# Token stage of a graph and expert network kernel: blocks of 2, 5 and six times 7 tiles, expert weights loaded by SyncE, padding rows by plain transfers

### What is the reference?

```python
edge_index = jnp.stack([src, dst])
xn = _layernorm(x, axis=-1)
x = x + _L0_gnn_ref(xn, edge_index, W, a_l, a_r) + _L0_mix_ref(xn[None], Wqkv, Wout, bout)[0]
x = x + _L0_ffn_ref(_layernorm(x, axis=-1)[None], gamma, beta, Wr, br, W1, b1, W2, b2)[0]

def _L0_ffn_ref(x, gamma, beta, Wr, br, W1, b1, W2, b2):
    xn = (x - mu) * jax.lax.rsqrt(var + EPS) * gamma + beta
    logits = jnp.einsum('bsd,de->bse', xn, Wr) + br
    top_vals, top_idx = jax.lax.top_k(logits, K)          # K = 2 of E = 8
    w = jax.nn.softmax(top_vals, axis=-1)
    for e in range(E):
        h = jax.nn.gelu(jnp.einsum('bsd,dh->bsh', xn, W1[e]) + b1[e], approximate=False)
        y_e = jnp.einsum('bsh,hd->bsd', h, W2[e]) + b2[e]
        y = y + y_e * w_full[..., e, None]
    return y
```

### What was edited?

The blocks now have 2, 5 and six times 7 tiles, so there are eight. Every buffer keeps room for seven tiles, and every operation on a block is cut to the block's own tiles; what of the diff is only this is left out below. SyncE, not ScalarE, loads the expert weights: behind the base load of each block from the second on it issues those of one or two experts. The padding rows are written by SyncE, with one plain transfer for each expert to the row read from padi, instead of by GpSimd with indirect stores. The combine stage keeps its seven blocks of seven.

```diff
@@ -46,6 +46,7 @@
 LAG = 3
 AHEAD = 6
 BLOCKS = 7
+TOKENS = (2, 5, 7, 7, 7, 7, 7, 7)
...
-        T = NB // BLOCKS
+        T = max(TOKENS)
+        first_of = [sum(TOKENS[:m]) for m in range(len(TOKENS) + 1)]
+        BLOCKS = len(TOKENS)
...
+        def block_of(i):
+
+            m = max(m for m in range(BLOCKS) if first_of[m] <= i)
+            return m, i - first_of[m]
 
         def row(i):
             return g.acc[:, i, :].rearrange("p (h f) -> p h f", f=HW)[:, :, 0:GF]
@@ -1260,9 +1268,19 @@
             for m in range(BLOCKS):
                 if m >= 2:
                     sp.wait_ge(norm_ready, m - 1)
-                sp.dma_start(base[:, m % 2, :, :], g.base_d[m * T * 128:(m + 1) * T * 128, :].rearrange("(t p) f -> p t f", p=128)).then_inc(base_in[m % 2], 16)
+                sp.dma_start(base[:, m % 2, 0:TOKENS[m], :], g.base_d[first_of[m] * 128:first_of[m + 1] * 128, :].rearrange("(t p) f -> p t f", p=128)).then_inc(base_in[m % 2], 16)
                 if m == 0:
                     sp.dma_start(brbc[:, :], g.brx_d.partition_broadcast(128)).then_inc(br_in, 16)
+                if m >= 1:
+                    for e in range(NE * (m - 1) // (BLOCKS - 1), NE * m // (BLOCKS - 1)):
+                        sp.dma_start(g.w1s[:, e, :, :], g.w1g_d[e].rearrange("(k p) h -> p k h", p=128)).then_inc(g.late_in, 16)
+                        sp.dma_start(g.w2s[:, e, :, :], g.w2[e].rearrange("(k p) h -> p k h", p=128)).then_inc(g.late_in, 16)
+            sp.wait_ge(pad_ready, 1)
+            for e in range(NE):
+                at = sp.value_load(padi[0:1, e:e + 1], min_val=0, max_val=NE * CAP - 128)
+                sp.dma_start(g.xs_d[ds(at, 128), :], zrow[:, :]).then_inc(pad_out, 16)
+            sp.wait_ge(g.late_in, 16 * (2 + 2 * NE))
+            sp.wait_ge(pad_out, 16 * NE)
 
         @block.gpsimd
         def _(pool):
@@ -1270,35 +1288,30 @@
                 k = m % 3
                 after(pool, g, pos_ready, m + 1)
                 for s in range(2):
-                    for c in range(T):
-                        n = 128 if m * T + c < NB - 1 else last_rows
+                    for c in range(TOKENS[m]):
+                        n = 128 if first_of[m] + c < NB - 1 else last_rows
                         pool.indirect_dma_start(g.xs_d, bass.IndirectOffsetOnAxis(ap=posi[0:n, k, s, c:c + 1], axis=0),
                                                 xf[0:n, k, c, :], None).then_inc(sent[k], 16)
-            pool.wait_ge(pad_ready, 1)
-            for e in range(NE):
-                pool.indirect_dma_start(g.xs_d, bass.IndirectOffsetOnAxis(ap=padi[:, e:e + 1], axis=0), zrow[:, :], None).then_inc(pad_out, 16)
             for k in range(3):
-                pool.wait_ge(sent[k], 16 * 2 * T * len(range(k, BLOCKS, 3)))
-            pool.wait_ge(pad_out, 16 * NE)
+                pool.wait_ge(sent[k], 16 * 2 * sum(TOKENS[k::3]))
 
         @block.scalar
         def _(act):
             def deviation(m):
                 act.wait_ge(var2_ready, m + 1)
-                act.activation(std2[:, m % 2, :], var2[:, m % 2, :], ACT.Sqrt).then_inc(std2_ready, 1)
+                act.activation(std2[:, m % 2, 0:TOKENS[m]], var2[:, m % 2, 0:TOKENS[m]], ACT.Sqrt).then_inc(std2_ready, 1)
 
             def normalise(m):
                 k = m % 3
                 act.wait_ge(norm_ready, m + 1)
                 if m >= 3:
-                    act.wait_ge(sent[k], 16 * 2 * T * (m // 3))
-                for c in range(T):
-                    act.activation(xf[:, k, c, 0:D].rearrange("p (h f) -> p h f", f=GF), row(m * T + c), ACT.Identity,
+                    act.wait_ge(sent[k], 16 * 2 * sum(TOKENS[k:m:3]))
+                for c in range(TOKENS[m]):
+                    act.activation(xf[:, k, c, 0:D].rearrange("p (h f) -> p h f", f=GF), row(first_of[m] + c), ACT.Identity,
                                    bias=shift[:, m % 2, c:c + 1], scale=r12[:, m % 2, c:c + 1]).then_inc(xf_ready, 1)
 
             def turned(m):
-                for c in range(T):
-                    i = m * T + c
+                for i in range(first_of[m], first_of[m + 1]):
                     act.wait_ge(xft_ready, i + 1)
                     if i >= 2:
                         act.wait_ge(lg_ready, i - 1)
@@ -1306,11 +1319,8 @@
 
             def exponential(m):
                 act.wait_ge(diff_ready, m + 1)
-                act.activation(el[:, :], dl[:, :], ACT.Exp).then_inc(el_ready, 1)
-
-            for e in range(NE):
-                act.dma_start(g.w1s[:, e, :, :], g.w1g_d[e].rearrange("(k p) h -> p k h", p=128)).then_inc(g.late_in, 16)
-                act.dma_start(g.w2s[:, e, :, :], g.w2[e].rearrange("(k p) h -> p k h", p=128)).then_inc(g.late_in, 16)
+                act.activation(el[:, 0:TOKENS[m]], dl[:, 0:TOKENS[m]], ACT.Exp).then_inc(el_ready, 1)
+
             for m in range(BLOCKS):
                 if m >= 1:
                     turned(m - 1)
@@ -1320,7 +1330,6 @@
                 normalise(m)
             turned(BLOCKS - 1)
             exponential(BLOCKS - 1)
-            act.wait_ge(g.late_in, 16 * (2 + 2 * NE))
...
             def residual(m):
                 k = m % 2
-                s4 = g.acc[:, m * T:(m + 1) * T, :].rearrange("p t (h f) -> p t h f", f=HW)
-                link(v.tensor_scalar(den[:, :, :], s4[:, :, :, GF], 1e-16, None, ALU.max))
-                link(v.reciprocal(rden[:, :, :], den[:, :, :]))
+                n = TOKENS[m]
+                s4 = g.acc[:, first_of[m]:first_of[m + 1], :].rearrange("p t (h f) -> p t h f", f=HW)
+                link(v.tensor_scalar(den[:, 0:n, :], s4[:, :, :, GF], 1e-16, None, ALU.max))
+                link(v.reciprocal(rden[:, 0:n, :], den[:, 0:n, :]))
                 x = heads(m)[:, :, 0:GF]
-                link(v.tensor_tensor(x, x, bc(rden[:, :, :].rearrange("p t h -> p (t h)").unsqueeze(2), [128, T * GH, GF]), ALU.mult))
+                link(v.tensor_tensor(x, x, bc(rden[:, 0:n, :].rearrange("p t h -> p (t h)").unsqueeze(2), [128, n * GH, GF]), ALU.mult))
                 v.wait_ge(base_in[k], 16 * (m // 2 + 1))
-                v.tensor_tensor(x, x, base[:, k, :, :].rearrange("p t (h f) -> p (t h) f", f=GF), ALU.add).then_inc(x2_ready, 1)
+                v.tensor_tensor(x, x, base[:, k, 0:n, :].rearrange("p t (h f) -> p (t h) f", f=GF), ALU.add).then_inc(x2_ready, 1)
...
                 if m >= 4:
-                    v.wait_ge(xf_ready, (m - 1) * T + 1)
+                    v.wait_ge(xf_ready, first_of[m - 1] + 1)
                 route(m - 1)
             choose(BLOCKS - 1)
             route(BLOCKS - 1)
```

More of the change, by code:

```diff
@@ L1252, in heads @@
         def heads(m):
-            return g.acc[:, m * T:(m + 1) * T, :].rearrange("p t (h f) -> p (t h) f", f=HW)
+            return g.acc[:, first_of[m]:first_of[m + 1], :].rearrange("p t (h f) -> p (t h) f", f=HW)
+        def block_of(i):
+            m = max(m for m in range(BLOCKS) if first_of[m] <= i)
+            return m, i - first_of[m]
         def row(i):
@@ L1333, in turn @@
                     pe.wait_ge(xft_copied, i - 1)
-                m, c = i // T, i % T
+                m, c = block_of(i)
                 for q in range(2):
@@ L1351, in places @@
                     pe.wait_ge(rank_read, m)
[L1352 to L1355, removed]
+                n = TOKENS[m]
+                u = pe.matmul(PB[:, 0:n * NE], g.ltb[:, :], both[:, 0:n, :], start=True, stop=(n == 1))
+                for c in range(n - 1):
+                    u = pe.matmul(PB[:, (c + 1) * NE:n * NE], onesb[:, :],
+                                  bc(both[:, c, :].unsqueeze(1), [128, n - 1 - c, NE]), start=False, stop=(c == n - 2))
                 u.then_inc(rank_ready, 1)
                 pe.wait_ge(start_read, m + 1)
-                for c in range(T):
+                for c in range(n):
                     u = pe.matmul(RB[:, 0:NE], onesb[:, :], both[:, c, :], start=False, stop=True, skip_group_check=True)
@@ L1362, in _ @@
             for m in range(BLOCKS):
[L1363 to L1367, removed]
+                for i in range(first_of[m], first_of[m + 1]):
+                    turn(i)
+                    if i > first_of[m]:
+                        logits(i - 1)
+                logits(first_of[m + 1] - 1)
                 places(m)
@@ L1399, in residual @@
                 v.wait_ge(x2_ready, m + 1)
-                for c in range(T):
-                    ins = v.bn_stats(stats[:, c, :], row(m * T + c))
+                for c in range(n):
+                    ins = v.bn_stats(stats[:, c, :], row(first_of[m] + c))
                 link(ins)
-                for c in range(T):
+                for c in range(n):
                     ins = v.bn_aggr(mv[:, k, c, :], stats[:, c, :])
                 link(ins)
-                v.tensor_scalar(var2[:, k, :], mv[:, k, :, 1], 1.0 + EPS, EPS * EPS, ALU.mult, ALU.add).then_inc(var2_ready, 1)
```

(52 more changed lines are left out.)

### Where does the old version spend its time?

How to read it: one execution, slowest core, us unless ns; L and a number is a source line. 1 busy time by engine, 2 the same in 40 slices (tenths; PEclk the granted TensorE clock), 3 DMA queues, 4 the chain that set the end, 5 groups by cost and what they waited for, 6 DMA issues and landing times. The chain is left out here.

```text
span 2419.3 us, 39558 instructions
## 1 busy us (share of the span) xinstructions
PE 1748.7 (72%) x7440; PEld 1144.6 (47%) x7441; DVE 1516.3 (63%) x4199; ACT 1019.2 (42%) x3486; POOL 1123.9 (46%) x1165
## 2 busy tenths in 40 slices
PE   5688777945788687777778777775451699999950
PEld 4344444523455454454545454453441466666640
DVE  6997677654666666767666665766662355555534
ACT  0344444512555565655656565554440122222210
POOL 0000000047777777777777777740377233333330
PEclk9899889976666877877877777877555899999985
DMA  2311112144555555555555555471632222222228
GB/s 62 126 52 53 58 48 61 55 129 142 150 146 149 151 155 151 148 152 148 157 151 157 151 152 145 139 85 36 218 124 103 99 66 62 65 66 61 66 75 278
DMA packets 177334, 277.70 MB, mean 115 GB/s; under 512 B 44902, under 2 KB 127998, under 8 KB 176915
## 3 DMA queue, kind: packets, MB, share of 16 engines
q0 software_dynamic: 55584, 147.22, 22.5%
q1 hardware_dynamic: 108824, 113.91, 15.5%
q10 hardware_dynamic: 12764, 14.79, 1.8%
HBM read 216.34 MB, written 59.47 MB: 114 GB/s over the span
## 5 line engine op out<-in xcount | busy, mean ns | idle before, releaser
L854 POOL DMA_INDIRECT all_store<-table_d,edges_colidx x832 | 837.6, 1007 | 765.6 <-DVE edges_colidx L862 508.0
L1185 ACT ACTIVATE edge_spare<-all_store,edge_w 128x65 f32<-128x65 f32 x2496 | 627.4, 336 | 280.1 <-PE bank L1140 277.4
L1140 PE MATMUL bank<-edge_spare 128*128 128x260 f32 x1664 | 633.5, 516 | 10.5 <-DVE edge_spare L925 7.9
L1028 DVE TENSOR_TENSOR mix_acc<-mix_acc,bank 128x260 f32 x832 | 349.8, 420 | 300.6 <-PE bank L1140 217.1
L1140 PEld LDWEIGHTS bank<-edge_spare 128*128 128x128 f32 x1664 | 370.1, 248 | 95.1 <-ACT edge_spare L1185 24.0
L1566 POOL DMA_INDIRECT ys_d<-expert_y,expert_goali x106 | 106.1, 1001 | 277.6 <-DVE expert_y L1680 266.2
L1594 PE MATMUL bank<-all_store,expert_xsT 128*128 x424 | 203.3, 602 | 2.3 <-ACT expert_xsT L1633 1.1
L1608 PE MATMUL bank<-all_store,expert_hT 128*128 x848 | 200.7, 379 | 1.2 <-DVE expert_hT L1665 1.2
L1103 PE MATMUL bank<-edge_hl,edge_spare 128*128 x832 | 109.5, 182 | 124.4 <-issue 123.4
L1660 DVE TENSOR_TENSOR expert_hb<-bank,expert_b1bc 128x512 f32<-128x512 f32 x106 | 73.3, 691 | 193.9 <-issue 105.4
L1103 PEld LDWEIGHTS bank<-edge_hl,edge_spare 128*128 128x128 bf16 x832 | 79.3, 99 | 225.5 <-issue 205.6
(11 more groups left out here) (278 smaller groups left out, 2360.3 us busy)
## 6 DMA issues: line engine op xcount, KB each, us to landing
expert_xs<-xs_d SPq DMA_DIRECT2D x106, 128.0 KB
all_store<-table_d,edges_colidx POOLq DMA_INDIRECT x832
edges_sort<-lrow_d SPq DMA_DIRECT2D x26, 512.0 KB, 4.2
edge_lbc<-lrow_d SPq DMA_DIRECT2D x26, 512.0 KB, 4.4
table_d<-node_tab SPq DMA_DIRECT2D x50, 128.9 KB
token_tbase<-base_d SPq DMA_DIRECT2D x7, 896.0 KB
node_xin<-in_x SPq DMA_DIRECT2D x50, 125.0 KB
xnt_d<-node_xT SPq DMA_DIRECT2D x50, 125.0 KB, 2.5
```

Of the source, the lines that this page charges most:

```text
L854: pool.indirect_dma_start(gat[:, c % RING, :], None, g.table_d, bass.IndirectOffsetOnAxis(ap=g.colidx[:, c:c + 1], axis=0)).then_inc(gathe ...
L1028: v.tensor_tensor(a, a, AB[c % 4][:, 0:TW], ALU.add).then_inc(acc_done, 1)
L1140: pe.matmul(AB[c % 4][:, 0:TW], oh[:, (c // 4) % 2, c % 4, :], rhs[:, c % 6, :], start=True, stop=True).then_inc(agg_done, 1)
L1185: ins = act.activation(rhs[:, c % 6, h * HW:(h + 1) * HW], gat[:, c % RING, h * HW:(h + 1) * HW], ACT.Copy, scale=w[:, m % 2, j:j + 1])
```

### How long did it take before?

| what | value |
|---|---|
| time, median of 3 runs | 2400.6 us (2391.14 to 2420.08) |
| the profiled execution | 2420.88 us, span 2419.3 us |
| busy share of the span | PE 72%, DVE 63%, ACT 42%, POOL 46% |
| 1675 to 1728 us | DVE busy 26.94 us, ACT 12.37, POOL 0.00; DMA share 0.64 |
| 1728 to 1870 us | PE busy 55.83 us, DVE 75.39, ACT 48.46, POOL 110.73; DMA share 0.37 |
| 1885 to 2290 us | PE busy 396.86 us, granted clock 0.99 |

### What did the forecast say?

GpSimd's back-to-back stores were taken to set the end. A 25 us earlier start, net 17 us after the part given back, plus 10 us at the end made 27 us: 2373 us, range 2356 to 2391.

### Faster or slower?

New time over old: 0.9902, so faster.

The changed kernel takes 2383.33 us (median of 18 runs, 2372.23 to 2392.98); the kernel before, run beside it, takes 2406.64 us (18 runs). The ratio is 0.9902, with a 95% interval of 0.9881 to 0.9924. Of 2406.64 us that is 23.6 us less, with an interval of 18 to 29 us (the two medians differ by 23.3 us). The profiled execution took 2392.89 us, its span is 2391.3 us. The forecast was 2373 us from a kernel before of 2400.6 us, a gain of 27 us.

A forecast was written before the change was run, and what follows sets the result against it.

The forecast's parts named there:

- the earlier first store: Start of the token stage: GpSimd's first row store near 1703 us instead of 1728.5, 25 us earlier.
- the weight loads' move off ScalarE: Start of the stage: sixteen weight loads held ScalarE's square root until 1708.8 us; moving them takes 11 us of issue away.
- The small first blocks: Start, two tiles: 5 us load and statistics, 2 root, 5 normalising to logits, 6 block 1 statistics and the choice.
- The part given back: Row stores: GpSimd idles about 6 us, slow stores take about 2.5 us; of the 25 us, net 17 us stay.
- idle time on GpSimd between blocks 0 and 1: Four stores last about 7 us; block 1's positions come near 1716, after block 2's statistics: about 6 us idle.
- slow stores: Row stores beside wide VectorE operations take 2.46 us instead of 0.96; one more block overlapping costs about 2.5 us.
- The step that failed: End of the stage: eight padding stores of 1.26 us leave GpSimd for SyncE, written while stores run; 10 us gained.
- The rival way: Six later blocks each 5 us late, GpSimd running dry: 30 us lost, about 2404 us; slower by over 2% given 0.02.

### Why was the prediction right, and where it was wrong?

**The main cause of the gain is the earlier first store, and the larger part of that is the weight loads' move off ScalarE.** GpSimd issues 98 row stores one behind the other, and the token stage cannot end before them: in the kernel after, the last of them ends at 1839.30 us, while ScalarE was at the barrier from 1799.3 us on and VectorE from 1811.6. The prediction put the first store 25 us earlier; it came 27.3 us earlier, 15.96 us behind the stage's first load (that of block 0's base rows) instead of 43.29 us. In the kernel before, ScalarE's issue of the sixteen weight loads stood in the way:

```profile
1685.20 0.46 ACTq L1312 DMA_DIRECT2D all_store<-w1g_d  x1
...
1708.03 0.73 ACTq L1313 DMA_DIRECT2D all_store<-in_L_ffn_W  x1
1708.78 1.28 ACT L1288 ACT_TABLE_LOAD   x1 [32.31 <-issue]
1710.08 0.21 ACT L1288 ACTIVATE token_std<-token_var 128x7 f32<-128x7 f32 x1
```

With blocks of seven kept and only the weights (and the padding) moved to SyncE, the first store came after 28.87 us: 14.4 us of the gain. That is more than the 11 us predicted. The prediction took the row at 1708.8 us for the square root, but it is ScalarE's table load, and the root itself began at 1710.1; the table load's 1.28 us left the path too, to the time when the stage opens. And the statistics came some 2 us sooner: VectorE waited 3.9 us for block 0's base rows before, and 1.7 us without the sixteen loads beside them. The small first blocks gave the other 12.9 us, where the prediction's terms leave 14.

In the stage as a whole, the weights and the padding without small blocks gave 16.2 us (195.50 to 179.28), and the small blocks on top of them 5.5 us. With small blocks but the weights back on ScalarE the first store came after 33.00 us, the stage was only 4.7 us shorter than before (190.79 us), and the kernel's ratio to the one before was 0.9977 (0.9944 to 1.0009), a gain not told from zero. Both variants hold the 2.0 us of the stage's end that is told of below.

**The part given back was sized right.** The prediction expected about 6 us of idle time on GpSimd between blocks 0 and 1 and about 2.5 us more of slow stores. The stretch of row stores grew from 136.44 to 144.08 us, 7.6 us: GpSimd stood idle once for 5.2 us, which is 4.9 us above its usual gap of 0.3, and 2.7 us are in the rest. The cause of the idle time was the one predicted: the positions of block 1 came at 1706.65 us, behind the seven-tile statistics of block 2 (to 1702.23). The slow stores stand beside VectorE's wide operations. These are the first of them in the kernel after:

```profile
1694.79 2.02 DVE L1407 TENSOR_TENSOR mix_acc<-mix_acc,token_rden 128x1792 f32<-128x1792 f32 x1
1695.22 2.46 POOL L1293 DMA_INDIRECT xs_d<-token_xf,token_posi  x1 [90.66 <-DVE token_posi L1469]
1696.85 2.02 DVE L1409 TENSOR_TENSOR mix_acc<-mix_acc,token_tbase 128x1792 f32<-128x1792 f32 x1
1697.98 1.74 POOL L1293 DMA_INDIRECT xs_d<-token_xf,token_posi  x1 [0.30 <-issue]
1700.03 0.96 POOL L1293 DMA_INDIRECT xs_d<-token_xf,token_posi  x1 [0.30 <-issue]
```

Each of the two ends about 0.9 us behind the end of the wide operation beside it. The third, beside VectorE's statistics, takes 0.96 us, as undisturbed ones do. The Trainium skill, page "SBUF — State Buffer", section "SBUF: two separate sides", says that while VectorE runs an operation in one of its two-port modes, GpSimd is locked out of a port pair that the two share and cannot write its descriptors. The trace agrees in the pattern, with 2.46 and 1.74 us instead of 0.96 beside these f32 operations; whether these operations hold that port pair no run here shows. One more block overlaps the stores, and so one more pair of them is slow: six pairs instead of five, 2.3 us.

**The step that failed is the end of the stage.** The prediction took the issue time of the eight padding stores, eight times 1.26 us, and called all 10 us of it gained. The stage's end, from the last row store to the expert stage's first load, shrank by 2.0 us, from 15.77 to 13.77 us. SyncE did write the padding under the stores, and the issue time did go, 10.2 us. But 3.1 us came back because the last tile of 106 rows, sent in small packets, now lands in the open instead of under the padding stores; with the short tile stored first in the last block the end was 3.1 us shorter and the drain unchanged. And 5.1 us came back in GpSimd's drain, the DRAIN instruction in its queue for which the other engines stand at the stage's barrier: 8.05 us instead of 2.99. So 10.2 - 3.1 - 5.1 = 2.0 us. With the padding put back on GpSimd the stage was only 2.2 us longer than in the kernel after, with a drain of 2.99 us again. The prediction read the end from busy rows, in which neither a drain nor a landing shows; the gap of 5.6 us between the last padding store and the expert stage (1875.08 to 1880.70) could be read from its rows and was taken as a constant.

**The rival way did not come about.** It said that the weight loads, queued on SyncE ahead of base loads and competing with the row stores, would leave GpSimd without work at each later block, for about 2404 us. They cost nothing that the path shows: VectorE waited for a base load once, 1.0 us, at block 0, whose base load no weight load stood ahead of; the DMA share under the stores rose from 0.37 to 0.52; and the row stores' own stretch grew by no more than the idle time and the slow stores explain. With blocks of seven, the weight loads under the stores left that stretch as it was, 136.56 us against 136.44.

**The sum.** By the traces the stage gained 27.3 - 7.6 + 2.0 = 21.7 us against a predicted 25 - 8.5 + 10, about 27 us, and the kernel gained 23.6 us. A start 2.3 us better than forecast hid a quarter of the 8 us missed at the end, and that is luck: the table load and the sooner statistics were not in the forecast. The kernel's time alone doesn't show the miss, since its interval, 18 to 29 us, holds 27 as well as 21.7.

**What stays open.** What sets the drain. It took 8.05 us with 98 stores, in four kernels, 8.38 us with 102, and 2.99 us with 106, in three kernels, whether padding or the short row store stood last. So at 98 and at 106 the order doesn't matter, and the length is not a steady function of the number. The number isn't shown to be the cause: in the three kernels with the short drain SyncE wrote no padding, in the five with a long one it wrote eight or four of the padding blocks, and no run has one without the other. In the same traces the drain behind the expert stage's 106 indirect stores took 8.40 us in all eight kernels, also where the token stage's took 2.99:

```profile
L1496 POOLq DRAIN  x1: 8395/8395/8395, 2341.1 to 2341.1; - x1
```

That one is of the kernel before. The split of the end between landing and drain doesn't hang on it.

### What carries over to other kernels?

Where one engine issues a long unbroken row of stores, look for what holds its first one; a queue of loads issued by an engine that also computes is a wait which shows only as "issue" ahead of its first operation, and splitting the first block does little while it stands (here the stage was 4.7 us shorter with the queue in place and 21.7 us without it). When an operation is taken from the end of a stage, don't count its duration as gained: ask what was landing or draining beneath it, and look at the queue's drain and semaphore rows, since the busy rows don't have them. Two small blocks at the front pay only the difference: here 12.9 us of earlier start for 7.5 us of idle time and slower stores.

### What did the runs show of the hardware that was not expected?

- GpSimd's drain at the end of the token stage is long, repeats closely, and doesn't follow the number of indirect stores steadily: 8.05 us (8047 to 8053 ns) with 98 stores, 8.38 us with 102, 2.99 us with 106, the same to the nanosecond in three kernels with 106. At the end of the expert stage it is 8395 ns in all eight. The DMA share during the 8.05 us is 0.00. The drain ahead of the token stage, which runs while other engines still work, takes from 21.5 to 33.1 us in the same eight traces, with code that no variant changes.
- An indirect store of 106 rows instead of 128 keeps GpSimd 1.56 us instead of 0.96 and lands late: behind it the DMA queue moved 240 packets of 0.11 MB, 212 of them under 512 B, at 23 GB/s, and the drain began 4.9 us after the store's end; behind a store of 128 rows it began after 1.8 to 2.5 us.
- Sixteen loads of 512 KB in a row took ScalarE 23.6 us to issue: 0.46 us for the first, 5.59 us for the seventh, 1.99 and 0.73 us in turn for the last six, at a DMA share of 0.79 up to the first store. Spread over the stage on SyncE each took 0.47 to 1.59 us.
